# Two gated layers of attention and feed-forward: tokens in four groups of 256 instead of two batches of 512

### What is the reference?

```python
x = x + tanh(g_xattn[0]) * L0_xattn(layernorm(x), ctx)   # 16 heads of 8, softmax over 154 keys, then W1, relu, W2
x = x + tanh(g_ffn[0])   * L0_ffn(layernorm(x))          # silu(x wg) * (x wu), hidden 384, int8 weights scaled
x = x + tanh(g_xattn[1]) * L1_xattn(layernorm(x), ctx)   # 16 heads of 8, softmax over 154 keys, then Wo
x = x + tanh(g_ffn[1])   * L1_ffn(layernorm(x))          # router: best 2 of 8 experts, softmax of the two logits

# L1_ffn, all experts for all tokens, F = 344 (padded to 352 in the kernel)
g = einsum('td,edf->tef', xt, Wg); u = einsum('td,edf->tef', xt, Wu)
y = einsum('tef,efd->ted', silu(g) * u, Wd)
out = einsum('ted,te->td', y, combine)
```

### What was edited?

Groups, units and pairs.

- Tokens go through both layers in four groups of 256 (half a batch) instead of two batches. A unit is one group by two quarters of the heads (again sixteen units, each with eight scans and five exps tiles of 512 columns, now two matmuls of 256 each).
- The weights of the queries, keys and values are permuted so that a unit writes adjacent heads.
- A unit of the expert layer is a pair of tiles of 128 channels by 256 tokens, 11 for each group, 44 in all: twelve matmuls of 256 columns instead of six of 512. The elementwise operations keep their width of 512; where the two tiles of a pair share one expert, GpSimd weighs both in one operation, otherwise by parts.
- The router, the bias additions and the storing of its weights are done by group (four times at half the size); the weights come back as 32 broadcast rows of 256 tokens instead of 16 of 512.
- EARLY grows from 6 to 13. The gated values and the router's weights get tiles of their own; buffers of the context's weights are laid over each other.
- All four lists are new. The load of the first expert weights (load.0) now stands ahead of the keys in the list that the DMA queue of SyncE follows.

```diff
 FP = 352
 ET = E * FP // 128
-TILES = B * ET
+
+GROUPS = B * HALF
+PAIRS = ET // 2
+TILES = GROUPS * PAIRS
 SCALE = DH ** -0.5
 CLAMP = 10000.0
...
-EARLY = 6
-
-H_SLOTS, ROW_SLOTS = 14, 4
+EARLY = 13
+
+H_SLOTS, ROW_SLOTS = 13, 4
 
 CHUNKS = 4
 CHUNK = ET * 128 // CHUNKS
 
 
 def units():
-    return [(l, b, j) for l in range(2) for b in range(B) for j in range(J)]
+
+    return [(l, b, h, p) for l in range(2) for b in range(B) for h in range(HALF) for p in range(2)]
 
...
-    "tensor": """
-        norm.0.0.0 normed.0.0.0 keys.0 normed.0.0.1 norm.0.0.1 norm.0.1.0 turn.0.0.0 query.0.0.0 scale_q
...
-        query.1.0.0 exps.7.0 exps.7.1 turn.2.0.1 exps.7.2 query.1.0.1 exps.7.3 bias.2.0 exps.7.4 rests.7 share.6
-        values.7 share.7 scan.8.0 load.2 scan.8.1 join.0.1.0 scan.8.2 scan.8.3 join.0.1.1 mlp_up.1.0 scan.8.4
...
-        share.14 exps.15.3 exps.15.4 up.2 rests.15 up.3 weigh.2 weigh.3 values.15 up.4 share.15 up.5 join.1.1.0
-        clamp.15.2 up.6 out_proj.1.0 join.1.1.1 up.7 out_proj.1.1 down.0 down.1 norm.3.1.0 weigh.4 norm.3.1.1
-        weigh.5 normed.3.1.0 normed.3.1.1 up.8 turn.3.1.0 weigh.6 down.2 down.3 turn.3.1.1 down.4 weigh.7
-        route.1 down.5 weigh.8 down.6 up.9 down.7 comb.1 up.10 up.11 up.12 up.13 up.14 up.15 down.8 up.16 up.17
-        up.18 down.9 down.10 down.11 down.12 up.19 up.20 weigh.9 up.21 down.13 down.14 down.15 down.16 down.17
...
+    "tensor": """
+        load.0 keys.0 keys.1 turn.0.0.0 query.0.0.0 turn.0.0.1 turn.0.1.0 query.0.0.1 query.0.1.0 turn.0.1.1
+        query.0.1.1 values_in.0 scan.0.0 scan.0.1 values_in.1 scan.0.2 scan.0.3 scan.0.4 scan.0.5 scan.0.6
...
+        scan.6.1 load.1 query.1.0.0 shift.5 values.4 scan.6.2 scan.6.3 exps.5.0 turn.1.0.1 exps.5.1 scan.6.4
...
+        mlp_up.1.0 shift.6 scan.7.6 scan.7.7 mlp_down.1.0 turn.2.0.1 scan.8.0 scan.8.1 exps.6.0 exps.6.1 shift.7
+        scan.8.2 query.1.0.1 scan.8.3 rests.6 scan.8.4 scan.8.5 exps.6.2 exps.6.3 scan.8.6 scan.8.7 exps.6.4
...
+        exps.15.2 exps.15.3 up.9 rests.15 exps.15.4 up.10 values.15 route.0.1 down.0 down.1 down.2 turn.3.1.0
+        down.3 down.4 down.5 route.1.0 down.6 comb.0.1 down.7 share.15 down.8 up.11 down.9 down.10 up.12 up.13
+        up.14 up.15 up.16 comb.1.0 up.17 up.18 up.19 down.11 down.12 up.20 down.13 join.1.1.1 down.14
+        out_proj.1.1 down.15 down.16 down.17 up.21 up.22 up.23 up.24 up.25 up.26 up.27 turn.3.1.1 down.18 up.28
+        down.19 up.29 up.30 up.31 route.1.1 up.32 down.20 up.33 down.21 down.22 down.23 down.24 comb.1.1 down.25
+        down.26 down.27 down.28 down.29 down.30 down.31 down.32 up.34 down.33 up.35 up.36 up.37 up.38 up.39
+        up.40 up.41 up.42 down.34 up.43 down.35 down.36 down.37 down.38 down.39 down.40 down.41 down.42 down.43
...
+def parts_of(n):
+
+    t = 2 * (n % PAIRS)
+    parts = [(e, first, end, i, i + 1) for i in range(2) for e, first, end in experts_of(t + i)]
+    if len(parts) == 2 and parts[0][0] == parts[1][0]:
+        parts = [parts[0][:4] + (2,)]
+    return parts
+
...
                         sp.dma_start(ws[:], a["ws"]).then_inc(ld_moe, 16)
-
-            sp.wait_ge(e_full, 5 * (LAST - J))
-            for m in range(B * E):
-                b, e = m // E, m % E
+            sp.wait_ge(pv_full, L0_UNITS)
+            for m in range(GROUPS * E):
+                group, e = m // E, m % E
+                b, h = divmod(group, HALF)
+                tokens = slice(HT * h, HT * (h + 1))
                 if e == 0:
-                    sp.wait_ge(tr_read, tr_turn[("comb", b)] + 1)
-                    sp.dma_start(comb_rows[b], comb_t[:, b, :]).then_inc(comb_out, 16)
-                    sp.wait_ge(comb_out, 16 * (b + 1))
+                    sp.wait_ge(tr_read, tr_turn[("comb", b, h)] + 1)
+                    sp.dma_start(comb_rows[b][:, tokens], comb_t[:, group % 2, :]).then_inc(comb_out, 16)
+                    sp.wait_ge(comb_out, 16 * (group + 1))
                 if m >= ROW_SLOTS:
-                    sp.wait_ge(weighed, last_tile_of(m - ROW_SLOTS) + 1)
-                sp.dma_start(comb_row[:, m % ROW_SLOTS, :], comb_rows[b, e:e + 1, :].broadcast_to([128, T]))\
+                    sp.wait_ge(weighed, last_pair_of(m - ROW_SLOTS) + 1)
+                sp.dma_start(comb_row[:, m % ROW_SLOTS, :], comb_rows[b, e:e + 1, tokens].broadcast_to([128, HT]))\
                     .then_inc(comb_in[m % ROW_SLOTS], 16)
-            for b in range(B):
...
                     wait_product(pool, n)
                     pool.wait_ge(*before)
-                    for e, first, end in experts_of(t):
-                        if first:
+                    for k, (e, first, end, i, j) in enumerate(parts_of(n)):
+                        if k:
                             link(ins)
-                        m = b * E + e
+                        m = n // PAIRS * E + e
                         pool.wait_ge(comb_in[m % ROW_SLOTS], 16 * (m // ROW_SLOTS + 1))
-                        h = e_h[first:end, n % H_SLOTS, :]
-                        ins = nc.gpsimd.tensor_tensor(h, h, comb_row[first:end, m % ROW_SLOTS, :], ALU.mult)
+                        h = e_h[first:end, n % H_SLOTS, HT * i:HT * j].rearrange("p (i t) -> p i t", t=HT)
+                        row = comb_row[first:end, m % ROW_SLOTS, :]
+                        ins = nc.gpsimd.tensor_tensor(
+                            h, h, row.unsqueeze(1).broadcast_to([end - first, j - i, HT]), ALU.mult)
                     ins.then_inc(weighed, 1)
                     before = (weighed, n + 1)
...
-                    l, b, j = UNITS[u]
+                    l, b, h, p = UNITS[u]
                     dve.wait_ge(tr_full, tr_turn[step] + 1)
-                    t4 = tr.rearrange("p (q g c) -> p q g c", q=QT, g=G)
+                    t4 = tr.rearrange("p (q g c) -> p q g c", q=QH, g=2 * G)
                     link(nc.vector.reciprocal(rden[:], t4[:, :, :, DH]))
-                    if l and j == 0:
-                        dve.wait_ge(tr_full, both(tr_turn, "join", 0, b) + 1)
+                    if l and p == 0:
+                        dve.wait_ge(tr_full, tr_turn[("join", 0, b, h)] + 1)
+                    heads = slice(2 * G * DH * p, 2 * G * DH * (p + 1))
                     nc.vector.tensor_tensor(
-                        o_tok[:, b, :, :].rearrange("p q (g j d) -> p q g j d", g=G, j=J)[:, :, :, j, :],
-                        t4[:, :, :, 0:DH], rden[:].unsqueeze(3).broadcast_to([128, QT, G, DH]),
+                        o_tok[:, b, QH * h:QH * (h + 1), heads].rearrange("p q (g d) -> p q g d", d=DH),
+                        t4[:, :, :, 0:DH], rden[:].unsqueeze(3).broadcast_to([128, QH, 2 * G, DH]),
                         ALU.mult).then_inc(tr_read, 1)
                 elif kind in ("mlp_down", "out_proj", "ffn_down"):
...
-                    b = step[1]
-                    turn = g_turn[step]
-                    if b == 0:
+                    _, b, h = step
+                    rows = slice(QH * h, QH * (h + 1))
+                    turn = g_turn[step]
+                    if (b, h) == (0, 0):
                         dve.wait_ge(ld_moe, 16 * 4)
                     wait_g_full(dve, turn)
-                    bank = g_bank(turn)[:, 0:QT * E].rearrange("p (q e) -> p q e", q=QT)
-                    nc.vector.tensor_tensor(logit[:], bank, bs[:].unsqueeze(1).broadcast_to([128, QT, E]),
+                    bank = g_bank(turn)[:, 0:QH * E].rearrange("p (q e) -> p q e", q=QH)
+                    nc.vector.tensor_tensor(logit[:, rows, :], bank, bs[:].unsqueeze(1).broadcast_to([128, QH, E]),
                                             ALU.add).then_inc(g_read[turn % 2], 1)
...
                 elif kind == "scan":
                     _, u, k = step
-                    l, b, j = UNITS[u]
+                    l, b, h, p = UNITS[u]
                     n = 2 * QT * u + k
-                    if j == 0 and k % (2 * QH) == 0:
-                        pe.wait_ge(q_in[l * B + b][k // (2 * QH)], 16 * 3)
-                    if k == 0 and j == 0:
+                    i, half = divmod(k, 2)
+                    q, j = QH * h + i // 2, 2 * p + i % 2
+                    if k == 0 and p == 0:
+                        pe.wait_ge(q_in[l * B + b][h], 16 * 3)
                         pe.wait_ge(zeroed, 1 + 2 * l)
-                    if k == 0 and b == 0:
+                    if (b, h) == (0, 0) and half == 0:
                         if l or j:
                             pe.wait_ge(k_ready[l], j + l)
                         else:
                             pe.wait_ge(k_first, 1)
                     if n >= 2:
                         pe.wait_ge(a_read, n - 1)
-                    half = k % 2
-                    queries = q_st[l][:, b, j, (k // 2) * 128:(k // 2 + 1) * 128]
+                    queries = q_st[l][:, b, j, q * 128:(q + 1) * 128]
                     mm(ps[:, A_BANK[n % 2], 0:2 * S], queries, k_st[l][:, j, b, 2 * S * half:2 * S * (half + 1)])\
```

(102 more changed lines are left out.)

350 lines of the change are left out of this document (175 added, 175 removed).

### What does the profiler show before the change?

The page is one execution under the profiler, slowest core; times in us unless marked ns, Lnnn a source line. Parts: engine busy times, 40 slices in busy tenths (PEclk is TensorE's granted clock), DMA queues, the critical chain, the costliest instruction groups (busy, mean ns, idle before and its releaser), DMA issues. The chain is left out here.

```text
span 282.9 us, 4238 instructions
## 1 busy us (share of the span) xinstructions
PE 252.3 (89%) x1372; PEld 182.1 (64%) x1372; DVE 208.1 (74%) x543; ACT 129.1 (46%) x267; POOL 117.1 (41%) x107
## 2 busy tenths in 40 slices
PE   1569979999996889979996999998999999999995
PEld 0246534667663568645464456687789998898985
DVE  4866689977875589999899596796984438837543
ACT  2356876766686435437565256322431114303220
POOL 6630300002739320130002006981699836986960
PEclk9999999999997999999998799999999999999999
DMA  5765740023002700003000040110012111111000
GB/s 147 118 107 153 162 181 0 0 65 142 0 2 56 260 0 3 1 20 93 2 0 0 3 146 4 37 39 0 25 54 64 50 37 23 53 63 48 2 1 37
DMA packets 10569, 15.58 MB, mean 55 GB/s; under 512 B 2210, under 2 KB 7716, under 8 KB 10164
## 3 DMA queue, kind: packets, MB, share of 16 engines
q1 hardware_dynamic: 9600, 14.92, 19.0%
q10 hardware_dynamic: 948, 0.40, 0.5%
HBM read 10.63 MB, written 0.56 MB: 40 GB/s over the span
## 5 line engine op out<-in xcount | busy, mean ns | idle before, releaser
L547 POOL TENSOR_TENSOR e_h<-e_h,q_st 128x512 f32<-128x512 f32 (+3 forms) x55 | 71.1, 1293 | 48.3 <-DVE e_h L912 43.0
L805 DVE TENSOR_REDUCE mx<-ps 128x2 f32<-128x308 f32 x128 | 56.4, 470 | 12.3 <-PE ps L929 11.0
L929 PE MATMUL ps<-k_st,q_st 128*128 128x308 f32 x128 | 49.3, 418 | 4.0 <-DVE mx L805 3.3
L631 ACT ACTIVATE ex<-ps 128x512 f32<-128x512 f32 x80 | 45.3, 598 | 15.9 <-PE ps L929 14.9
L929 PEld LDWEIGHTS ps<-e_down,e_h 128*128 128x128 f32 x352 | 42.2, 192 | 1.4
L929 PE MATMUL ps<-e_down,e_h 128*128 128x128 f32 x352 | 42.6, 275 | 0.0
L499 POOL TENSOR_SCALAR rstd<-mv 128x2 f32<-128x2 f32 x16 | 3.5, 218 | 89.5 <-DVE mv L773 89.0
L929 PEld LDWEIGHTS ps<-k_st,q_st 128*128 128x128 f32 x128 | 25.0, 201 | 21.5 <-DVE mx L805 13.3
L929 PE MATMUL ps<-qk_hi,w_hi 128*128 128x512 f32 x88 | 37.0, 421 | 0.4 <-DVE xn L899 0.4
L929 PE MATMUL ps<-q_st,k_st 128*128 128x512 f32 x80 | 34.5, 455 | 1.9 <-ACT q_st L624 1.6
L929 PE MATMUL ps<-qk_lo,w_hi 128*128 128x512 f32 x88 | 34.8, 396 | 0.0
(11 more groups left out here) (108 smaller groups left out, 378.5 us busy)
## 6 DMA issues: line engine op xcount, KB each, us to landing
q_st<-comb_rows SPq DMA_DIRECT2D x16, 256.0 KB, 3.2
w_raw<-in_experts SPq DMA_DIRECT2D x2, 1408.0 KB, 6.4
q_st<-qk_hi SPq DMA_DIRECT2D x16, 128.0 KB, 3.3
e_down<-in_experts SPq DMA_DIRECT2D x1, 1408.0 KB, 6.0
q_st<-qk_lo SPq DMA_DIRECT2D x8, 128.0 KB, 3.2
q_st<-q_st SPq DMA_DIRECT2D x6, 160.0 KB, 3.8
w_raw<-in_f_int SPq DMA_DIRECT2D x1, 576.0 KB, 3.9
x<-in_x SPq DMA_DIRECT2D x4, 128.0 KB, 3.7
```

Of the source, the lines that this page charges most:

```text
L547: ins = nc.gpsimd.tensor_tensor(h, h, comb_row[first:end, m % ROW_SLOTS, :], ALU.mult)
L631: nc.scalar.activation(ex[:, u % 2, t, :], ps[:, E_BANK[n % 2], :], ACT.Exp).then_inc(e_read, 1)
L805: nc.vector.tensor_reduce(mx[:, u % 2, k // 2, 2 * (k % 2):2 * (k % 2) + 2], ps[:, A_BANK[n % 2], 0:2 * S].rearrange("p (h s) -> p h s", h=2),
L929: return nc.tensor.matmul(o, lhsT, rhs, start=start, stop=stop, skip_group_check=True)
```

### What were the times without the change?

| | |
|---|---|
| median of 3 runs | 285.84 us (284.79 to 288.22) |
| the profiled execution | 284.66 us, its span 282.9 us |
| TensorE (PE) busy | 252.3 us, 89% of the span |
| VectorE (DVE) busy | 208.1 us, 74% |
| ScalarE (ACT) busy | 129.1 us, 46% |
| GpSimd (POOL) busy | 117.1 us, 41% |
| mean granted TensorE clock | 0.981 of full speed |

### What was predicted before the run?

Attention, up to about 190 us, was taken as bound by VectorE where it flows, the expert stage by TensorE. Terms 7 + 3 + 4 - 2 - 3 = 9 us gave 277 us, range 265 to 290.

### What happened to the run time?

Slower: a run takes 1.4% more time than it did.

The changed kernel takes 289.85 us (median of 4 runs, 289.47 to 290.40) where the kernel before, run beside it, takes 286.00 us (4 runs, 284.79 to 288.22): a ratio of 1.0137, interval 1.0087 to 1.0187. It is slower, by about 4 us. (Some executions of a kernel come in a slower state; the ratios leave these out, the medians do not.) The profiled execution took 289.47 us, with a span of 287.7 us; PE is busy 251.9 us of it (88%), DVE 220.6 (77%), ACT 129.8 (45%), POOL 124.5 (43%).

A forecast was written before the change was run, and what follows sets the result against it.

The forecast's parts named there:

- 7 us from holes that close: VectorE in attention: hole at 80 to 100 us mostly closes, about 6 us, and 1 to 2 at 140 to 160.
- 3 us from a wait of TensorE that goes: TensorE's wait on the last norm near 190 us goes, filled by expert pairs of earlier groups: about 3 us.
- 4 us from expert pairs moved forward: Seven more early tiles move from the end into attention: up to 9.8 us, counted as about 4 because VectorE pays.
- 2 us for narrower matmuls: Expert matmuls on TensorE: 264 more at half the width, about 0.12 us per 256 columns, costing 1 to 2 us.
- 3 us for more router passes: Router on VectorE: two more passes cost an estimated 3 us.
- counter-case: Expert matmuls at 0.15 us, weight load unhidden, add 16 us; with expert weights ahead of keys, near 293 us; slower 0.16.

### Why was the prediction wrong?

The prediction said 277 us, 9 us faster: 7 us from holes that close, 3 us from a wait of TensorE that goes, 4 us from expert pairs moved forward, less 2 us for narrower matmuls and 3 us for more router passes. The kernel was slower: 289.85 us, 1.0137 times the kernel before (1.0087 to 1.0187). That lies just inside the stated range of 265 to 290 us, but on the other side of the kernel before.

**The main cause of the loss is the new order of the lists over the first 75 us, not the regrouping.** With the start of the kernel before put back and GpSimd's long operations moved away from the first group's norm (a memset ahead of it, the splits of the weights behind it), the kernel of four groups took 285.57 us, 0.9982 times the kernel before (0.9945 to 1.0019): the whole loss is gone.

The changed kernel is held at two places. First, the 1.4 MB load of expert weights and the second layer's keys stand ahead of the first queries in the order that the DMA queue follows, so that VectorE's first maxima come at 26.3 us instead of 17.3; with these two moved late they came at 20.3 us. Second, GpSimd's list has the splits around the first group's norm: the variance is ready at 59.6 us, GpSimd comes to it at 62.0, and VectorE's two norm operations then take 3.54 us beside the next splits instead of 0.60.

Mending one place alone gained nothing. With the old start alone the kernel took 290.77 us (1.0178, 1.0115 to 1.0242), and the first group's norm was out at 66.7 us, against 66.6 in the changed kernel. With seven of the eight splits moved alone it took 290.37 us (1.0105, 1.0065 to 1.0145): that norm came 3.0 us earlier, but the moved splits met the next one, which took 3.44 us instead of 0.59, and layer 0 was through (its last maximum) at 97.8 us instead of 98.0.

How the loss divides between the two places is not settled, for neither run mends its place cleanly. In the first, ScalarE's half of the first split was late with the load while GpSimd's list still had that split ahead of the bias additions, and VectorE waited 3.21 us for these. In the second, the memset still ran beside the norm (2.59 us). And most of what the start gains is gone before the splits: with first maxima between 16.3 and 26.3 us, eight kernels of four groups (the changed one and seven with steps moved) had the fifth unit's last maximum between 59.6 and 62.0 us.

In these eight kernels the span from layer 0's last maximum to the end was always 188.5 to 190.8 us, so what layer 0 loses, the kernel loses. That is the path for part of the loss: from the changed kernel to the one with both places mended, layer 0 is through 1.7 us earlier and the profiled span 2.6 us shorter, while the medians are 4.3 us apart. The rest is not traced. The granted TensorE clock is not it: in the profiled run of the changed kernel it falls to 0.5 (1.2 of 2.4 GHz) while TensorE waits for the queries and stays there from 22.7 to 39.8 us, but the other three runs, at 0.988 of full speed on average instead of 0.958, were no faster. In the kernel before, the load, the second layer's keys and the first split put early made the first maxima 6.7 us late and the time 1.0229 times as long (1.0136 to 1.0323), about 6.5 us; a memset met a norm there too, so that this is not the start alone.

**The first failed step is the start, which the sum left out.** The prediction named the weights' load ahead of the keys only as a small part of its counter-case, without a price, and the splits in GpSimd's list not at all. The diff showed that the load and both layers' keys now go first; in the profile of before the DMA engines are busy 0.65 and 0.68 of the first two stretches of 20 us, so a delay of the first queries could have been looked for. What the step was worth is the 4.3 us between 289.85 and 285.57 us (1.0137 and 0.9982 times the kernel before). Without that loss the forecast of 277 us is still 9 us too low: no net gain of its sum arrived.

**The second is the 7 us of closing holes: it took idle time of VectorE for gain.** The hole between the layers, from 80 to 100 us, did close in part (VectorE 11.83 to 15.79 us busy, 4 us, not 6) and the one from 140 to 160 us by 0.8. But from 100 to 140 us VectorE fell from 37.3 to 33.8 us. Over the first 200 us its busy time rose from 158.2 to 162.0 us, and in the kernel with both places mended to 162.1: some 4 us of idle time were filled, but not with work taken from the end. VectorE's whole busy time grew from 208.1 to 220.6 us, and from 200 us on it had 58.6 us left to do where it had 49.8 before. Some of the new work is the router's, below. Some is that small operations on 16 numbers a row became dearer, single ones of them reaching 0.69 and 1.59 us instead of 0.17 while GpSimd was at a long operation. The groups of the kernel before and of the changed one:

```profile
L819 DVE TENSOR_TENSOR mx_parts<-mx,mx_parts 128x16 fp32r<-128x16 f32 x16 | 2.8, 175 | 0.6
...
L883 DVE TENSOR_TENSOR pick<-iota,top_f 128x32 f32<-128x32 f32 x4 | 0.8, 192 | 0.1
```

```profile
L846 DVE TENSOR_TENSOR mx_parts<-mx,mx_parts 128x16 fp32r<-128x16 f32 x16 | 5.6, 351 | 0.5
...
L912 DVE TENSOR_TENSOR pick<-iota,top_f 128x16 f32<-128x16 f32 x8 | 2.3, 282 | 0.3
```

The first line of each has the same operation, as often: twice the time. So even with both places mended the grouping into four earned nothing that could be measured (0.9982).

**The 3 us of TensorE's wait on the last norm** were not there to win: in the kernel before TensorE stands still for 0.69 us at that norm.

```profile
192.40 0.49 PE L960 MATMUL ps<-ident,xn 128*128 128x128 f32 x2 [0.69 <-DVE xn L782]
```

And the last group's join, projection, norm and router now stand in the middle of the expert stage: from 200 us on TensorE took 85.1 us to the end of its work instead of 79.7, with about the same left to do.

**The 4 us of earlier expert pairs** did not come. The list allows 13 early pairs instead of 6, but attention ended later (last values at 192.5 us instead of 178.2, and at 189.8 with both places mended), and by 200 us TensorE had begun 6 of the down products where it had begun 8 before, and 11 of the up products where it had begun 11. Work moved ahead inside a stage that itself got longer is not work saved. Reordering the end gained nothing either: with both places mended and up and down products alternating at the end, the kernel took 286.38 us, 0.9999 times the kernel before (0.9965 to 1.0034), with TensorE's last 31.28 us in one piece. That fits an end that is bound by how much TensorE has to do; one other order was tried.

**The width was judged rightly**: 256 columns start 0.117 us apart, where 0.12 was estimated, and 512 columns 0.233. The counter-case said 293 us, for a weight load not hidden at 0.15 us a matmul and for the weights' load ahead of the keys. It was wrong in the first and named, without a price, one part of what did cost time; that its 293 us lies nearer to the 289.85 us measured than 277 does is luck, for the 16 us of its narrow matmuls did not come.

**The router's 3 us was too small**: its operations on VectorE add up to 15.3 us in four passes instead of 7.6 in two. Half the tokens cost nearly as much for each operation (0.17 to 0.18 us for 16 numbers a row in six of the eight cases of the second line of the fences above, 0.19 for 32), and the other two took 0.6 us. Of the 15.3 us, 12.4 come after 195 us, in the stage that TensorE bounds; what they cost the kernel there was not measured.

**What stays open**: with both places mended, the exponentials still start 3.2 us later than in the kernel before (31.3 against 28.1 us). A unit of two quarters needs all four quarters' keys stacked by the second unit, and the trace shows ScalarE stacking the last quarter at 25 to 27 us instead of 34 to 37; that this is what holds the start back was not tried. Nor is it settled how much of the mended kernel's time the dearer small operations cost, nor what holds the fifth unit near 61 us however early the scans start.

### What carries over to other kernels?

When a change rewrites the engines' lists, walk the start of each list by hand, up to the second norm, for what now stands ahead of the first critical transfer, and for long operations of GpSimd that stand in or beside a chain of short ones that everything waits for. Two holds on one path can hide each other: mended one at a time, neither experiment gained here (1.0178 and 1.0105), and both together took the loss away (0.9982). So read in the trace whether the later milestone moved before dropping a suspect, and whether the mend itself moved a wait to another engine. And the idle time of a hole is a bound on the gain, not the gain: count what the change adds to the same engine, at the small sizes it will have.

### What did the runs show of the hardware?

A long operation of GpSimd holds some of VectorE's short ones for its whole length: two norm operations on 128x128 took 0.60 us alone and 3.54 us while splits of 128x704 (1.68 us each) ran, each of the two about as long as one split, and 2.59 us beside a memset of 3.51 us, ending with it. The maxima read from PSUM beside the splits kept their 0.47 us. The Trainium skill, page "SBUF — State Buffer", section "Who interferes with whom", says that VectorE and GpSimd share one pair of ports under an exclusive lock held for a whole instruction, that an operation of VectorE in a two-port mode needs it, that tensor_scalar (here the norm's) can run in such a mode, and that tensor_reduce (here the maxima) on trn2 never contends. The times in the trace agree with that rule, 3.54 us against 0.60 for the one kind and 0.47 us unchanged for the other; the mode itself stands in no trace.

GpSimd's weighing of one tile costs by columns and not by partitions: 1.30 us for 512 columns, and 0.74 to 0.78 us for 256 whether 32 or 128 partitions take part. So weighing pairs by parts made 95 operations of 79.8 us out of 55 of 71.1 us.

```profile
L568 POOL TENSOR_TENSOR e_h<-e_h,v_rest 128x256 f32<-128x256 f32 x32 | 23.6, 737 | 3.4
...
L568 POOL TENSOR_TENSOR e_h<-e_h,v_rest 32x256 f32<-32x256 f32 x16 | 12.4, 775 | 1.3
```

TensorE waited for it only 0.57 us, at the very end; whether the longer work of GpSimd cost VectorE time was not separated.
